# An image-and-text transformer block: new prologue, steady schedule and tail, and an experts' last product that yields features

**Profile.** The page is one execution under the profiler, slowest core; times in us unless marked ns, Lnnn a source line. Parts: engine busy times, 40 slices in busy tenths (PEclk is TensorE's granted clock), DMA queues, the critical chain, the costliest instruction groups (busy, mean ns, idle before and its releaser), DMA issues.

```text
span 583.4 us, 13884 instructions
## 1 busy us (share of the span) xinstructions
PE 541.2 (93%) x5540; PEld 499.8 (86%) x5540; DVE 329.3 (56%) x798; ACT 292.3 (50%) x689; POOL 215.8 (37%) x233
## 2 busy tenths in 40 slices
PE   6778899999999999999999999999999999899575
PEld 4567788889998999899999999899999999898574
DVE  2555866684556653675456653675547645655331
ACT  1346565566535653565436653555446653564121
POOL 2133433344524543343423542344434442434022
PEclk8989999999999999999899989999999989898877
DMA  7452212000011001100011001100010001000000
GB/s 222 78 171 76 82 46 83 29 11 11 1 50 38 11 1 29 49 11 10 1 51 37 11 1 34 44 11 11 8 43 10 2 2 40 1 1 2 21 0 21
DMA packets 13817, 19.86 MB, mean 34 GB/s; under 512 B 2274, under 2 KB 10137, under 8 KB 13721
## 3 DMA queue, kind: packets, MB, share of 16 engines
q1 hardware_dynamic: 13219, 18.44, 10.9%
q10 hardware_dynamic: 534, 0.53, 0.3%
HBM read 14.89 MB, written 5.13 MB: 34 GB/s over the span
## 4 chain that ended last, share of the span: by engine, by line
PE 77%; ACT 8%; DVE 7%; issue 4%; POOL 2%; DMA 1%; ACTq 0%; DVEq 0%
PE psD L371 15%; PE psD L372 12%; PE psD L373 12%; PE psC L505 6%; PE psS L483 6%; PE psD L391 5%; PE psT L493 4%; PE psD L416 3%; PE psD L469 2%; PE psD L470 2%; PE psD L471 2%; ACT prob L615 2%; POOL prob L991 1%; ACT V L576 1%; DVE mx L887 1%
## 5 line engine op out<-in xcount | busy, mean ns | idle before, releaser
L371 PE MATMUL psD<-XT_hi,Wqkv_hi 128*128 128x276 f32 x384 | 126.9, 330 | 2.0 <-DVE XT_lo L684 2.0
L1008 POOL TENSOR_TENSOR prob<-prob,rc 69x552 f32<-69x552 f32 x64 | 72.3, 1130 | 152.3 <-DVE rc L919 152.3
L991 POOL TENSOR_TENSOR prob<-prob,mx 69x552 f32<-69x552 f32 x64 | 70.8, 1107 | 141.5 <-DVE mx L887 141.5
L372 PE MATMUL psD<-XT_lo,Wqkv_hi 128*128 128x276 f32 x384 | 114.8, 299 | 0.0
L373 PE MATMUL psD<-XT_hi,Wqkv_lo 128*128 128x276 f32 x384 | 114.2, 297 | 0.0
L371 PEld LDWEIGHTS psD<-XT_hi,Wqkv_hi 128*128 128x128 f32 x384 | 75.6, 197 | 8.4 <-issue 1.6
L882 DVE TENSOR_TENSOR prob<-psS,bias 69x552 f32<-69x552 f32 x64 | 46.4, 726 | 53.3 <-PE psS L483 53.3
L373 PEld LDWEIGHTS psD<-XT_hi,Wqkv_lo 128*128 128x128 f32 x384 | 76.1, 198 | 0.0
L372 PEld LDWEIGHTS psD<-XT_lo,Wqkv_hi 128*128 128x128 f32 x384 | 76.1, 198 | 0.0
L917 DVE TENSOR_REDUCE sm<-prob 69x8 f32<-69x552 f32 x64 | 46.0, 719 | 47.2 <-ACT prob L615 47.2
L643 ACT CAST ctxT_hi<-psC 128x276 fp32r<-128x276 f32 x64 | 24.9, 389 | 68.4 <-PE psC L505 68.4
(11 more groups left out here) (162 smaller groups left out, 1207.3 us busy)
## 6 DMA issues: line engine op xcount, KB each, us to landing
xt<-xp SPq DMA_DIRECT2D x9, 384.0 KB, 3.1
stage<-wqkv SPq DMA_DIRECT2D x6, 384.0 KB, 4.4
out<-act_f SPq DMA_DIRECT2D x8, 276.0 KB
h_res<-h SPq DMA_DIRECT2D x4, 276.0 KB
xt<-h SPq DMA_DIRECT2D x4, 276.0 KB
text<-txt SPq DMA_DIRECT2D x8, 128.0 KB, 2.5
h<-txt SPq DMA_DIRECT2D x8, 128.0 KB
act_f<-wqkv SPq DMA_DIRECT2D x2, 384.0 KB, 6.5
```

The lines of the kernel that those rows point to most:

```text
L371: pe.matmul(out_ap, w[0], x[0], start=first, stop=False)
L372: pe.matmul(out_ap, w[0], x[1], start=False, stop=False)
L991: pool.tensor_tensor(pr[:], pr[:], mx[m % 2][:].unsqueeze(2).to_broadcast((S, 2 * GB, S)), ALU.subtract).then_inc(shifted, 1)
L1008: pool.tensor_tensor(pr[:], pr[:], rc[m % 2][:].unsqueeze(2).to_broadcast((S, 2 * GB, S)), ALU.mult).then_inc(probs_ready, 1)
```

**Starting point.**

| what | value |
|---|---|
| median of 3 runs | 586.56 us (584.38 to 589.16) |
| profiled execution | 585.26 us, span 583.4 us |
| granted TensorE clock, mean | 0.952 |
| TensorE busy | 541.2 us, 93% |
| weight load busy | 499.8 us, 86% |
| VectorE busy | 329.3 us, 56% |
| ScalarE busy | 292.3 us, 50% |
| GpSimd busy | 215.8 us, 37% |
| chain that ended last | TensorE 77%, ScalarE 8%, VectorE 7%, issue 4%, GpSimd 2%, DMA 1% |

**Computes.**

```python
h = layernorm_affine(concat([cls, patches @ W + b]) + pos)        # 37 rows of 256
h = concat([h, txt])                                              # 69 rows
q, k, v = heads(ln(h) @ Wq), heads(ln(h) @ Wk), heads(ln(h) @ Wv) # 16 heads of 64
probs = softmax(q @ k.T / 8 + relative_bias)
h = h + (probs @ v) @ Wo
x = ln(h)
logits = x @ gate_w                                               # 8 experts, the best 2 kept
w = softmax(top2(logits))
s = silu(x @ Wu[e]) * (x @ Wv[e])                                 # 64 wide per expert
h = h + sum over the kept e of w_e * (s_e @ Wo_e)
```

**Patch.**

- The experts' last product ("down") gives features by tokens, like the other dense products. ScalarE copies it out of PSUM, and six transposes ("yback") at the head of the next body, or of the tail, bring it back to rows, where VectorE adds the residual.
- The gate weights' rounded part and remainder lie side by side in one tile before their transpose, and each "mix" is one product over 16 rows where it was two over 8.
- The product that added position and bias to the patch tokens is gone. Rows of position are loaded, GpSimd adds the bias, and VectorE adds the sum as it takes the tile out of PSUM (ScalarE copied it before).
- Normalising the rows goes from ScalarE and VectorE to GpSimd.
- In the prologue the first two patch tiles, and their normalisation, stand ahead of the slots, which begin at slot 5 of body -1; the first three weight pieces are split there, two of their remainders by GpSimd. The bias is stored and loaded in two halves.
- The last body becomes a tail of its own: transposes of the identity fill a wait, normalising is shared by VectorE and ScalarE, the last product runs in the old form but feature tile by feature tile into three banks, and each row tile is stored when it is done.

```diff
-        5: (v + [("xf", f, 0), ("xf", f, 1), ("woa", a, 0)] + qk, [("woa", a, 1)]),
-        6: (qk + [("wT", k, 0)], v + [("mix", k, i) for i in range(FT)]),
-        7: (qk, v + [("down", k, 0), ("down", k, 1)]),
+        5: (v + xf + [("woa", a, 0)] + qk, [("woa", a, 1)]),
+        6: (qk[:1] + [("wT", k, 0)] + qk[1:] + [("mix", k, 0)],
+            [("mix", k, 1)] + v[:1] + [("mix", k, 2)] + v[1:] + [("mix", k, 3)]),
+        7: (qk + early_tok, v + [("down", k, 0), ("down", k, 1)]),
...
-        0: (qk + [("wob", k, 0)], [("wob", k, 1)] + v),
+        0: ([("yback", k - 1, 0), ("yback", k - 1, 1)] + qk + [("wob", k, 0)], [("wob", k, 1)] + v),
...
-    tok = [("tok", t, 0) for t in ([0, 1] if b < 0 else [b + 2]) if t < XTILES]
+    tok = [("tok", b + 2, 0)] if 1 <= b < XTILES - 2 else []
+    early_tok = [("tok", 2, 0)] if b < 0 else []
...
-BODIES = range(-1, GROUPS + 1)
+BODIES = range(-1, GROUPS)
+TAIL = [("yback", LAST - 1, 0), ("yback", LAST - 1, 1)] + [(kind, LAST, i) for kind, i in (
+    ("wob", 0), ("wob", 1), ("aback", 0), ("aback", 1), ("xb", 0), ("xb", 1), ("u", 0), ("logit", 0), ("v", 0), ("u", 1),
...
+START = [("tok", 0, 0), ("tok", 1, 0), ("xf", 0, 0), ("xf", 0, 1)]
+FIRST_SLOT = 5
...
                     for kt in range(KT):
-                        pe.matmul(ps[:, 0:D], xt[side][:, kt, :], Wtok[:, kt, :], start=(kt == 0), stop=False)
-                    mm = pe.matmul(ps[:, 0:D], where[:].rearrange("p a b -> p (a b)")[:, r:r + P], posb[:, :],
-                                   start=False, stop=True)
+                        mm = pe.matmul(ps[:, 0:D], xt[int(g == 1)][:, kt, :], Wtok[:, kt, :], start=(kt == 0),
+                                       stop=(kt == KT - 1))
...
-                    pe.matmul(ps[:, 0:COLS], select[:, i, :], wT[0][:, :], start=True, stop=False)
-                    mm = pe.matmul(ps[:, 0:COLS], select[:, i, :], wT[1][:, :], start=False, stop=True)
+                    mm = pe.matmul(ps[:, 0:COLS], select[:, i, :], wT[:, :], start=True, stop=True)
...
+                    for f in range(FT):
+                        if i == 0:
+                            pe.wait_ge(s_lo, g * FT + f + 1)
+                        mm = three(ps[:, 0:COLS], [w[:, f, P * i:P * i + P] for w in Wdown], [x[:, f, :] for x in sT],
+                                   f == 0, f == FT - 1)
+                elif kind == "yback":
+                    wait_taken(Job("down", g, 0), Job("down", g, 1))
                     for t in ((0, 1), (2,))[i]:
-                        rows, at = slice(RT * t, RT * t + RT), D * (t % 2)
-                        for f in range(FT):
-                            if t == 0:
-                                pe.wait_ge(s_lo, g * FT + f + 1)
-                            hi, lo = (x[:, f, rows] for x in sT)
-                            pe.matmul(ps[0:RT, at:at + D], hi, Wdown[0][:, f, :], start=(f == 0), stop=False)
-                            pe.matmul(ps[0:RT, at:at + D], hi, Wdown[1][:, f, :], start=False, stop=False)
-                            mm = pe.matmul(ps[0:RT, at:at + D], lo, Wdown[0][:, f, :], start=False, stop=(f == FT - 1))
+                        for k in range(KD):
+                            at = D * (t % 2) + P * k
+                            mm = pe.transpose(ps[0:RT, at:at + P], aT[:, k, RT * t:RT * t + RT], ident[:, :])
...
+            def tail(g):
...
+                keep_clock(30, psT[:, 1, :])
...
             pe.wait_ge(masks_made, 1)
-            keep_clock(20)
+            keep_clock(16, psS[:, 1, :])
...
+            dense("tok", 0, 0)
             pe.wait_ge(table_consts, 16 * 2)
             pe.matmul(psC[0:HEADS, 0, 0:NREL], table_sb, onehot_sb, start=True, stop=True).then_inc(rel_done, 1)
-            pe.wait_ge(masks_made, 3)
+            dense("tok", 1, 0)
...
+            keep_clock(40, psS[:, 1, :])
+            dense("xf", 0, 0)
+            dense("xf", 0, 1)
...
-                    if (b, n) == (-1, 1):
-                        keep_clock(36)
+            tail(LAST)
...
+            def normalise_back(g):
+                w = ln["back"]
+                pool.wait_ge(ln_rstd["back"], g + 1)
+                for t in range(TILES):
+                    last = pool.tensor_scalar(xn[:, t, :], h_res[g % 2][:, t, :], w["mv"][0:RT, t, 0:1],
+                                              w["rs"][0:RT, t:t + 1], ALU.subtract, ALU.mult)
+                last.then_inc(ln_out["back"], 1)
...
                     if back and n == 1:
                         power("back", b - 1)
+                        normalise_back(b - 1)
+                    if front and n == 3:
+                        power("front", b + 1)
+                        normalise_front(b + 1, tiles)
...
+                    if n == 6 and b + 3 < XTILES:
+                        add_bias(b + 3)
```

More of the change, by code:

```diff
@@ L556, in dense @@
                 act.wait_ge(dense_done, job.number + 1)
[L557 to L562, removed]
+                if kind == "xf":
                     act.copy(images(XT[0][:, i, :])[:, :, 1:NTOK], patch_columns(ps, g))
@@ L593, in dense, with high_part @@
                 elif kind == "wT":
[L594 to L599, removed]
[L600 to L610 removed]
+                    act.copy(wT[:, :], ps[0:2 * E, 0:COLS]).then_inc(taken[job.bank], 1)
+            def high_part(g, t):
+                job = Job("mix", g, t)
+                act.wait_ge(taken[job.bank], job.before + 1)
+                act.copy(sT[0][:, t, :], act_f[:, t, :]).then_inc(s_hi, 1)
             def exp(m):
@@ L615, in exp, with tail @@
                 act.activation(pr[:], pr[:], ACT.Exp, scale=SCALE).then_inc(exp_done, 1)
+            def tail(g):
+                act.wait_ge(tail_shift, 1)
+                act.activation(xn[:, 2, :], h_res[g % 2][:, 2, :], ACT.Identity, bias=tail_shift_of[:],
+                               scale=ln["back"]["rs"][0:RT, 2:3]).then_inc(tail_rows_act, 1)
+                for kind, i in (("xb", 0), ("xb", 1), ("u", 0), ("logit", 0), ("v", 0), ("u", 1), ("v", 1), ("u", 2), ("v", 2)):
+                    dense(kind, g, i)
+                act.wait_ge(top_less, g + 1)
+                act.activation(gate[:], gate[:], ACT.Exp).then_inc(logit_exp, 1)
+                dense("u", g, 3)
+                dense("v", g, 3)
+                act.wait_ge(gate_whole, g + 1)
+                act.copy(gate_hi_part[:], gate_parts[:, :, 0:E]).then_inc(gate_rounded, 1)
+                dense("wT", g, 0)
+                for t in range(FT):
+                    high_part(g, t)
             act.dma_start(Wtok[:, 0:3, :], wtok[:, 0:3, :]).then_inc(wtok_loaded, 16)
@@ L636, in _ @@
                     if back and n == 7:
-                        for t in range(FT):
-                            job = Job("mix", b - 1, t)
-                            act.wait_ge(taken[job.bank], job.before + 1)
-                            act.copy(sT[0][:, t, :], act_f[:, t, :]).then_inc(s_hi, 1)
+                        high_part(b - 1, 2)
+                        high_part(b - 1, 3)
                     if alive(m):
@@ L669, in _ @@
                         dense(*j)
-                    if (b, n) == (-1, 3):
-                        act.wait_ge(clsT_done, 1)
-                        for k in range(KD):
-                            last = act.copy(images(XT[0][:, k, :])[:, :, 0], psS[:, 0, BATCH * k:BATCH * k + GB])
-                        last.then_inc(clsT_hi, 1)
+                    if back and n == 5:
+                        act.wait_ge(gate_whole, b)
+                        act.copy(gate_hi_part[:], gate_parts[:, :, 0:E]).then_inc(gate_rounded, 1)
+                    if back and n == 6:
+                        high_part(b - 1, 0)
+                        high_part(b - 1, 1)
                     for i in hi_at.get((b, n), ()):
@@ new lines, in top2_low_part, with tail @@
+            def top2_low_part(g):
+                dve.wait_ge(gate_rounded, g + 1)
+                lo_part(gate_parts[:, :, E:2 * E], gate_parts[:, :, 0:E], gate_hi_part[:]).then_inc(gate_ready, 1)
+            def tail(g):
+                res = h_res[g % 2]
+                dense("yback", g - 1, 0)
+                dense("yback", g - 1, 1)
+                dense("wob", g, 0)
+                dense("wob", g, 1)
+                dve.wait_ge(res_loaded[g % 2], 16 * (g // 2 + 1))
+                for k in range(KD):
+                    job = Job("aback", g, k)
+                    half = res[:, :, P * k:P * k + P]
+                    dve.wait_ge(dense_done, job.number + 1)
+                    dve.tensor_tensor(half, psD[0:RT, job.bank, 0:P * TILES].rearrange("p (t e) -> p t e", t=TILES), half,
+                                      ALU.add).then_inc(taken[job.bank], 1)
+                back_stats(g)
+                w = ln["back"]
+                dve.wait_ge(ln_rstd["back"], g + 1)
+                dve.scalar_tensor_tensor(tail_shift_of[:], w["mv"][0:RT, 2, 0:1], -1.0, w["rs"][0:RT, 2:3],
```

(114 more changed lines are left out.)

330 lines of the change are left out of this document (207 added, 123 removed).

**Forecast.** TensorE was taken to bound the kernel where the change acts. Savings of 10 us in the bodies, 4 in the prologue and 7 in the tail sum to 21 us, so 586.5 becomes 565.5 us, range 556 to 576.

**Effect.** Change in run time: +6.6%.

The changed kernel takes 626.08 us (623.20 to 633.02, 4 runs) against 585.79 us before: a ratio of 1.0662, 95% interval 1.0594 to 1.0731. It is 6.6% slower. One of its four runs, 633.02 us, showed a lower granted clock and a longer time than the rest; the ratio goes by the other three.

What follows compares the result with a forecast made beforehand.

Steps and rivals of the forecast that it cites:

- The step that failed: Steady part: TensorE is busy 59.27 of 60 us, so TensorE time removed there shortens the kernel directly.
- the strongest way to the other side: GpSimd normalising before the softmax's subtraction delays probabilities; with transposes' copy waits, 5 us a body, 600 us; slower: 0.03.
- The last product: Experts' last product, each body: 36 products (4.3 us) become 24 (3.1 us) plus six transposes; 0.6 us saved.
- The spreads: Spreading of the gate weights, each body: four of eight products go, at 0.13 us each; 0.5 us saved.
- Position and bias: Position product, two overlapping records of 428 ns per tile: its removal saves about 0.4 us of each tile.
- The three terms together: Last product, gate spreads and position product: 1.5 us for each of seven bodies, 10 us.
- The prologue: Before the steady part: token work no longer waits for the table, weight splits come earlier; 4 us saved.
- The tail: After the last scores: filler transposes, last product by feature tile and stores by tile give about 7 us.

**Why the prediction was wrong.**

**The main cause.** The change gave TensorE less work but made it wait, and in the steady part of the changed kernel each wait of 1.36 or 1.72 us was followed by a stretch at half clock. The steady part, from the first to the last score product, grew from 491.3 to 537.8 us, a body from 65.3 to 71.4 us. With the order of the gate spreads, the normalising of the back rows (those in front of the experts) and the place of the front statistics put back, and the normalising of the front rows (those of a later group) taken off GpSimd too (called the freed schedule below), a body takes 62.9 us and the kernel 574.4 us, against 585.4 of the kernel before. So waits and clock cost 8.5 us a body. Of these, 4.5 us are the half clock alone: transposes of the identity put into two of the waits, with the waits left as they were, brought the granted clock to 1.00 for 400 us and the kernel from 626.1 to 596.4 us. The other 4 us are the waits' own length: 1.6 us in slot 2, 1.1 us in slot 3, 1.4 us in slot 6. The rest of the change, in the freed schedule, was worth 11 us where 21 were forecast: in the profiles 7.4 us in the tail, 6.0 in the steady part, and 0.6 lost in the prologue.

**Where the waits came from.** TensorE has three PSUM banks for all dense results, in one fixed order, so whichever engine empties a bank late stops it.
- The gate spreads were set between V's jobs. VectorE's program has the softmax's sum between the first and the second spread, and the sum waits for an exponential. With the old order alone put back the kernel took 599.1 us, 27 us less.
- Normalising went to GpSimd, which needs 1.22 us a tile where ScalarE needed 0.59: 3.85 us in front of the softmax's subtraction, then a late exponential, a late copy of V, and TensorE idle for 1.72 us. With that alone put back the kernel took 607.6 us, 18.5 us less; put alone into the kernel before, it made that slower by 13.6 us.
- The front statistics on VectorE went in front of an expert activation: 0.9 us of waiting, but no half clock. Moving them back gained nothing by itself, because GpSimd's front normalising then fell in front of the next subtraction; off GpSimd both were gone, and the kernel fell further, from 581.7 to 574.4 us (by 5 us, if each is taken against the kernel before as measured beside it).

**The step that failed.** The forecast said that "TensorE time removed there shortens the kernel directly", since TensorE was busy 59.27 of 60 us. That holds only while nothing new makes TensorE wait, and the change rewrote the order of the other engines' work: TensorE was left idle for 3.4 to 4.3 of each 60 us, and the steady part took 46.5 us more, not 10 us less. The forecast did name GpSimd's normalising in front of the subtraction as the strongest way to the other side, with probabilities late by 2 us in two slots, 5 us lost a body and 600 us; the body lost 6.1 us net, 8.5 us against what it could have been. That rival was right in kind, for the back rows, but was given a chance of 0.03 only. The forecast gave no reason for so little, beyond GpSimd's busy time of 25 of 60 us. The room was there, but not at that place in its program. The interleaved spreads, the front statistics and the half clock in the steady part were not seen at all, and with them the time went past 600.

**The last product, 0.6 us forecast.** It saved nothing. The forecast had 12 products fewer in slot 7 and six transposes more in slot 0. The 12 products gave 1.17 us in slot 7, as worked out (4.3 less 3.1 us). But the six transposes and the wait behind them took 1.21 us of slot 0. The transposes take 0.61 us from start to start, as the forecast estimated. What it left out is the bank: TensorE stood idle 0.35 us until VectorE had taken the residual's bank, and its next two products started 0.64 and 0.23 us after the ones before them, where such a product takes 0.13. That is the other 0.6 us. With the old form alone put back in the freed schedule, the time stayed within a microsecond (573.6 against 574.4 us).

**The spreads, 0.5 us forecast.** The four products of eight went, but slot 6 became only 0.12 us shorter in the freed schedule (6.84 to 6.72 us). These two rows of it, of TensorE's timeline, show 0.39 us of waiting between the spreads, where the timeline of the kernel before marks none:

```profile
279.58 0.67 PE L504 MATMUL psD<-wT,select 16*128 16x276 f32 x2 [0.22 <-ACT V L675]
280.43 0.39 PE L504 MATMUL psD<-wT,select 16*128 16x276 f32 x1 [0.17 <-DVE act_f L864]
```

**Position and bias, 0.4 us forecast.** Slot 1 fell from 8.77 to 8.00 us. This term was right in kind and low in size. From the start of the token product to the next transposes it is 3.36 us in the kernel before (237.76 to 241.12 us) and 2.64 us in the freed schedule (238.68 to 241.32 us): 0.72 of the 0.77 us lie there. The two records overlap and still hold TensorE for 0.63 us from start to start (240.49 to 241.12 us), where the forecast read 0.4.

**The three terms together, 1.5 us a body and 10 us in all forecast.** Among bodies without half clock, the kernel before takes 63.75 us and the freed schedule 62.9: 0.8 us a body, 6.0 us over the steady part.

**The prologue, 4 us forecast.** Token work was to begin earlier, without waiting for the table. The prologue lost 1 us. The chain of the changed kernel there:

```profile
4.59 8.22 DMA pos_rows<-posx
12.95 0.73 POOL pos_rows L1138
...
14.96 0.42 DVE tokx L814
...
27.61 1.55 PE psD L442 x6
```

Token products did begin earlier, since they no longer wait for the table, which landed at 9.89 us in the kernel before. But their results wait for the position rows, which stand third from the end of ScalarE's loads and land at 12.8 us. The chain then ran through VectorE and GpSimd while TensorE was busy 1.54 of 10 us, and the first projections ran at a granted 0.54. The features' transposes begin at 27.61 us, where they began at 27.20.

**The tail, 7 us forecast.** It gained 7.2 us (59.0 to 51.8). In a stretch behind the fillers, 590 to 600 us, the granted clock was 1.00, where a stretch of the old tail had 0.58; over the tail it rose from 0.79 to 0.86. The forecast size came out. Fillers, the last product's new order and the stores by tile were not tried one by one, so which of them gave it, and whether 7 came out by more than luck, is open.

The Trainium skill, in TensorE: Matmul & The Clock Gate, section "A second HAM failure mode: psum-queue depth-cycling", tells of a kernel in which TensorE idles briefly between groups while it cycles through PSUM banks, and its clock swings between the two levels, each swing with its price. The trace agrees: waits of 1.36 and 1.72 us for a bank, then stretches at a granted 0.52 and 0.51, and none from 120 to 520 us once the waits were filled. But a wait doesn't always bring one: with the order of the gate spreads alone put back, the wait of 1.72 us stayed, and half clock followed it in three of five like bodies.

**What to carry to other kernels.**

Where one engine is busy 99% of the time, ask of every operation that a change moves which operation it now stands in front of, in that engine's own program, and who waits for that; an engine's free share says nothing about the place. Give work that frees the bottleneck's buffers a place ahead of anything that waits for a third engine. A wait of over a microsecond on TensorE can cost twice its length through the clock. Where it can't be removed it can be filled: transposes in two such waits gave back 30 us here.

**What the runs showed that was not expected.**

- Adding work made the kernel faster: 27 transposes a body, in waits of 1.36 and 1.72 us, took 4.5 us off each body. A wait of 0.95 us, left unfilled in the same kernel, brought no half clock.
- GpSimd's subtraction and product with two values per row takes 1.22 us for 92 rows of 256, while its product of two tiles of 128x276 takes 0.78 us. ScalarE did the first in 0.59 us; VectorE did it in 0.40 us in the tail, where GpSimd stood still, and in 0.99 us in the steady part, beside a GpSimd operation. For 128 rows of 256 in the kernel before it took 0.41 us in seven places where GpSimd stood still and 0.99 us in the one beside GpSimd's subtraction. The Trainium skill, in GPSIMD Engine Reference, section "4.1 Engine selection", says of elementwise work on GpSimd that "1-input is roughly line-rate", against about half of VectorE's speed with two. The trace doesn't agree for this operation, which has one tensor as its input: 1.22 us against VectorE's 0.40 or 0.99, and the measurement decides.
- How long a body takes is not the same from body to body of one kernel: in the freed schedule, bodies of 62.9 and 64.5 us stand side by side, with the same waits, by whether a stretch of half clock falls into them; the kernel before has bodies of 63.75 and 65.3 us in the same way. What decides that in a single body was not found.
